# A post-LN attention and FFN kernel: the v and gate-logit products with high and low weights side by side, their ranges added by ScalarE and VectorE

### Which function is being tuned?

```python
# x: (16, 256, 256) float32, D = 64, 3 memories, FFN width 1024
q = x @ Wq
gate = softmax(x @ Wg, axis=-1)
for i in range(3):
    k, v = x @ Wk[i], x @ Wv[i]
    w = decay_i ** max(s - t - 1, 0) * (s > t)          # constant mask
    scores = einsum('btd,bsd->bts', q, k) * w
    blended += gate[..., i:i + 1] * einsum('bts,bsd->btd', scores, v)
x = layernorm(x + blended @ Wo * out_scale)
h = silu(x @ w_gate) * (x @ w_up)
h_sparse = the two of each four neighbours of h that are largest in magnitude, the others 0
x = layernorm(x + h_sparse @ w_down)
```

### Which lines change?

In the turns 1 to 6 the product of a token tile is laid out anew. The high and the low weights lie side by side in one tile, so that the high tokens are multiplied with both by one matmul of 392 columns; the low tokens are multiplied with the high weights into the first 196 columns of the same bank. Before, it was three matmuls of 196 columns. A tile now takes 392 columns of a bank, so each bank holds one tile at a time: tiles 0 and 1 follow the first gate_up unit, tiles 2 and 3 the second, each after its bank was read out. ScalarE copies the right range (tokens x low weights) to v_sb, VectorE adds the left range to it. Both lists of work are changed in their order: on ScalarE the copies stand behind silu(c,0,0) and behind hs_high(p,1,1), on VectorE two additions stand behind the first select and two behind the first hs_low, and times_up(c,0,1) stands ahead of the second hs_low. The opening's two v products keep their form.

```diff
@@ -63,8 +63,8 @@
         wo_s = sil_all[:, 1, 0:V]
         wqk_h = sb("wqk_h", [P, KT, 4 * D], F32R)
         wqk_l = sb("wqk_l", [P, KT, 4 * D], F32R)
-        wvg_h = sb("wvg_h", [P, KT, VG], F32R)
-        wvg_l = sb("wvg_l", [P, KT, VG], F32R)
+        wvg = sb("wvg", [P, KT, 2, VG], F32R)
+        wvg_h, wvg_l = wvg[:, :, 0], wvg[:, :, 1]
         wo_h = sb("wo_h", [P, V], F32R)
         wo_l = sb("wo_l", [P, V], F32R)
         wgu_h = sb("wgu_h", [P, NG, 2, KT, GRP * P], F32R)
@@ -151,6 +151,7 @@
         qk_done, qk_hi, qk_lo = sem("qk_done"), sem("qk_hi"), sem("qk_lo")
         stacked_q0, stacked_12 = sem("stacked_q0"), sem("stacked_12")
         v_done, v_ready = sem("v_done"), sem("v_ready")
+        wide_done, low_v_ready, wide_ready = sem("wide_done"), sem("low_v_ready"), sem("wide_ready")
         zmax_ready, gate_step, gates_ready = sem("zmax_ready"), sem("gate_step"), sem("gates_ready")
         s_done, masked, av_done = sem("s_done"), sem("masked"), sem("av_done")
         gated_done, bl_step, blended = sem("gated_done"), sem("bl_step"), sem("blended")
@@ -454,6 +455,11 @@
                     act.wait_ge(v_done, n * PAIRS + k + 1)
                     high(v_sb[:, 2 * k:2 * k + 2], banks[k][:, 0:2 * VG].rearrange("p (t v) -> p t v", t=2), v_ready)
 
+            def low_v_copy(n, tiles):
+                for t in tiles:
+                    act.wait_ge(wide_done, (n - 2) * NT + t + 1)
+                    act.activation(v_sb[:, t], ps_a[t % 2][:, VG:2 * VG], ACT.Copy).then_inc(low_v_ready, 1)
+
             def bl_high(n):
                 act.wait_ge(blended, n * CB + CB)
                 high(blhl[:, :, 0], bl[:], bl_hi)
@@ -517,10 +523,11 @@
             def turn(c, turn_more=True):
                 p, n = c - 1, c + 1
                 silu(c, 0, 0)
+                low_v_copy(n, (0, 1))
                 hs_high(p, 1, 0)
                 hs_high(p, 1, 1)
+                low_v_copy(n, (2, 3))
                 magnitude(c, 0, 0)
-                v_copy(n)
                 silu(c, 0, 1)
                 magnitude(c, 0, 1)
                 silu(c, 0, 2)
@@ -628,7 +635,7 @@
             xT_high(0, (1,))
             twice_high(1)
             act.wait_ge(wvg_in, 16)
-            high(wvg_h[:].rearrange("p k d -> p (k d)"), wvg_raw, whi)
+            high(wvg_h, wvg_raw.rearrange("p (k d) -> p k d", k=KT), whi)
             part_high(0, ps_u[0])
             part_high(1, ps_u[1])
             v_copy(0, ps_y, (0,))
@@ -687,8 +694,15 @@
                 else:
                     low(qdup[:, 1], bank[:], qdup[:, 0], part_lo)
 
+            def v_add(n, t):
+                dve.wait_ge(low_v_ready, (n - 2) * NT + t + 1)
+                dve.tensor_tensor(v_sb[:, t], ps_a[t % 2][:, 0:VG], v_sb[:, t], ALU.add).then_inc(wide_ready, 1)
+
             def gate_max(n):
-                dve.wait_ge(v_ready, n * PAIRS + PAIRS)
+                if n < 2:
+                    dve.wait_ge(v_ready, n * PAIRS + PAIRS)
+                else:
+                    dve.wait_ge(wide_ready, (n - 2) * NT + NT)
                 dve.tensor_reduce(zmax[:], v_sb[:, :, NK * D:NK * D + NK], mybir.AxisListType.X,
                                   ALU.max).then_inc(zmax_ready, 1)
 
@@ -806,11 +820,15 @@
             def turn(c, turn_more=True):
                 p, n = c - 1, c + 1
                 select(p, 1, 0)
+                v_add(n, 0)
+                v_add(n, 1)
                 select(p, 1, 1)
                 times_up(c, 0, 0)
                 hs_low(p, 1, 0)
+                v_add(n, 2)
+                v_add(n, 3)
+                times_up(c, 0, 1)
                 hs_low(p, 1, 1)
-                times_up(c, 0, 1)
                 gate_max(n)
                 mask(n, 0)
                 times_up(c, 0, 2)
@@ -962,7 +980,7 @@
             xT_low(0, (1,))
             twice_low(1)
             dve.wait_ge(whi, 1)
-            low(wvg_l[:].rearrange("p k d -> p (k d)"), wvg_raw, wvg_h[:].rearrange("p k d -> p (k d)"), wlo)
+            low(wvg_l, wvg_raw.rearrange("p (k d) -> p k d", k=KT), wvg_h, wlo)
             part_low(0, ps_u[0])
             part_low(1, ps_u[1])
             dve.wait_ge(mask_in, 32)
@@ -1064,12 +1082,27 @@
                                                (wvg_h[:, k], wvg_l[:, k]), k == 0, k == KT - 1)
                     mm.then_inc(v_done, 1)
 
+            def wide_v(n, tiles):
+                for t in tiles:
+                    cols = slice(t * P, (t + 1) * P)
+                    if t >= 2:
+                        pe.wait_ge(wide_ready, (n - 2) * NT + t - 1)
+                    for k in range(KT):
+                        pe.matmul(ps_a[t % 2][:, 0:2 * VG], xT_h[:, k, cols], wvg[:, k].rearrange("p a d -> p (a d)"),
+                                  start=(k == 0), stop=False, skip_group_check=True)
+                        mm = pe.matmul(ps_a[t % 2][:, 0:VG], xT_l[:, k, cols], wvg_h[:, k], start=False,
+                                       stop=(k == KT - 1), skip_group_check=True)
+                    mm.then_inc(wide_done, 1)
+
             def scores(n, u, bank=ps_a[0], behind=1):
                 b, k = u // NK, u % NK
                 if n == 0:
                     pe.wait_ge(part_lo, min(u + 2, 1 + NK))
                 elif u == 0:
-                    pe.wait_ge(v_ready, n * PAIRS + 1)
+                    if n >= 2:
+                        pe.wait_ge(wide_ready, (n - 2) * NT + 3)
+                    else:
+                        pe.wait_ge(v_ready, n * PAIRS + 1)
                     pe.wait_ge(stacked_q0, n * 64)
                 elif u == 1:
                     pe.wait_ge(stacked_12, n * 64)
@@ -1085,7 +1118,10 @@
                 b, k = u // NK, u % NK
                 pe.wait_ge(masked, n * HEADS + u + 1)
                 if u == 0:
-                    pe.wait_ge(v_ready, n * PAIRS + PAIRS)
+                    if n >= 2:
+                        pe.wait_ge(wide_ready, (n - 2) * NT + NT)
+                    else:
+                        pe.wait_ge(v_ready, n * PAIRS + PAIRS)
                 if u == NK and bank_used:
                     pe.wait_ge(gated_done, n * CB + 1)
                 def vals(s):
@@ -1171,8 +1207,10 @@
                 p, n = c - 1, c + 1
                 first_gate_up(c, True)
                 if not last:
-                    v(n)
+                    wide_v(n, (0, 1))
                 gate_up(c, 0, 1)
+                if not last:
+                    wide_v(n, (2, 3))
                 gate_up(c, 0, 2, True, None if last else lambda: scores(n, 0))
                 if not last:
                     retrieve(n, 0)
```

### What does the profiler show before the change?

The page is one execution under the profiler, slowest core; times in us unless marked ns, Lnnn a source line. Parts: engine busy times, 40 slices in busy tenths (PEclk is TensorE's granted clock), DMA queues, the critical chain, the costliest instruction groups (busy, mean ns, idle before and its releaser), DMA issues.

```text
span 430.4 us, 6618 instructions
## 1 busy us (share of the span) xinstructions
PE 402.8 (94%) x2499; PEld 357.0 (83%) x2503; DVE 323.7 (75%) x565; ACT 196.8 (46%) x401; POOL 142.9 (33%) x203
## 2 busy tenths in 40 slices
PE   6997997999999999999999999999999999899960
PEld 3887885889988898989989898989889898788960
DVE  2576359995888779796888679796888679579980
ACT  4531444742383507742383507642383506554334
POOL 2308300504271316405271316405271316431005
PEclk9997899899999999999999999999999999999995
DMA  2957000190016100360015200340015000100002
GB/s 97 319 134 222 0 0 2 51 256 11 2 50 152 68 2 0 88 184 1 2 49 126 96 2 0 93 129 2 2 49 123 0 2 0 50 0 2 1 2 97
DMA packets 19974, 26.53 MB, mean 62 GB/s; under 512 B 2147, under 2 KB 15462, under 8 KB 19942
## 3 DMA queue, kind: packets, MB, share of 16 engines
q1 hardware_dynamic: 19654, 25.64, 20.6%
q10 hardware_dynamic: 288, 0.46, 0.3%
HBM read 12.72 MB, written 4.20 MB: 39 GB/s over the span
## 4 chain that ended last, share of the span: by engine, by line
PE 77%; DVE 12%; POOL 4%; ACT 3%; issue 2%; DMA 1%; POOLq 0%; SPq 0%; DVEq 0%; ACTq 0%
PE ps_g L1030 6%; PE ps_g L1032 6%; PE ps_g L1031 6%; PE ps_u L1030 6%; PE ps_y L1163 6%; PE ps_u L1032 6%; PE ps_u L1031 6%; PE ps_y L1164 5%; PE ps_y L1165 5%; PE ps_a L1080 4%; PE ps_a L1032 3%; PE ps_a L1031 3%; PE ps_a L1030 3%; PE ps_a L1098 2%; PE ps_a L1097 2%
## 5 line engine op out<-in xcount | busy, mean ns | idle before, releaser
L473 ACT ACTIVATE sil_all<-ps_g 128x512 f32<-128x512 f32 x64 | 37.9, 592 | 101.6 <-PE ps_g L1032 101.3
L1163 PE MATMUL ps_y<-wd_h,hs_h 128*128 128x256 f32 x224 | 65.7, 294 | 3.7 <-DVE hs_l L664 3.7
L765 DVE TENSOR_TENSOR h_all<-sil_all,ps_u 128x512 f32<-128x512 f32 x64 | 43.8, 684 | 28.5 <-PE ps_u L1032 24.5
L1164 PE MATMUL ps_y<-wd_l,hs_h 128*128 128x256 f32 x224 | 63.6, 284 | 0.0
L1165 PE MATMUL ps_y<-wd_h,hs_l 128*128 128x256 f32 x224 | 63.5, 283 | 0.0
L479 ACT ACTIVATE habs<-h_all 128x512 f32<-128x512 f32 x64 | 40.0, 626 | 31.4 <-DVE h_all L765 29.1
L1030 PE MATMUL ps_g<-x1T_h,wgu_h 128*128 128x512 f32 x128 | 52.1, 407 | 0.0
L1030 PE MATMUL ps_u<-x1T_h,wgu_h 128*128 128x512 f32 x128 | 50.8, 397 | 0.0
L1032 PE MATMUL ps_g<-x1T_h,wgu_l 128*128 128x512 f32 x128 | 50.6, 395 | 0.0
L1032 PE MATMUL ps_u<-x1T_h,wgu_l 128*128 128x512 f32 x128 | 50.5, 394 | 0.0
L1031 PE MATMUL ps_u<-x1T_l,wgu_h 128*128 128x512 f32 x128 | 50.5, 394 | 0.0
(11 more groups left out here) (204 smaller groups left out, 997.6 us busy)
## 6 DMA issues: line engine op xcount, KB each, us to landing
xT_in<-in_x_t SPq DMA_DIRECT2D x16, 256.0 KB, 4.3
xin<-in_x SPq DMA_DIRECT2D x8, 512.0 KB, 4.0
qdup<-qk SPq DMA_DIRECT2D x14, 256.0 KB, 3.9
kst<-k SPq DMA_DIRECT2D x28, 128.0 KB, 2.8
out_y<-x SPq DMA_DIRECT2D x7, 512.0 KB, 2.9
h_all<-in_w_gu SPq DMA_DIRECT2D x4, 512.0 KB, 8.4
kst<-qk SPq DMA_DIRECT2D x14, 128.0 KB, 3.8
x<-in_w_down SPq DMA_DIRECT2D x1, 512.0 KB, 4.7
```

Source lines behind the costliest of these rows:

```text
L473: act.activation(sil[m % 2], ps_g[m % 2][:], ACT.Silu).then_inc(sil_ready, 1)
L765: dve.tensor_tensor(h[g][:, m], sil[m % 2], ps_u[m % 2][:], ALU.mult).then_inc(h_ready, 1)
L1163: pe.matmul(dst, hs_h[g][:, m, cols], wd_h[:, g, j], start=opens, stop=False, skip_group_check=True)
L1164: pe.matmul(dst, hs_h[g][:, m, cols], wd_l[:, g, j], start=False, stop=False, skip_group_check=True)
```

### What were the times without the change?

| what | value |
|---|---|
| time, median of 3 (lowest, highest) | 433.59 us (432.05, 435.57) |
| the profiled execution: its time, its span | 432.21 us, 430.4 us |
| TensorE matmuls busy (x2499) | 402.8 us, 94% of the span |
| VectorE busy (x565) | 323.7 us, 75% |
| ScalarE busy (x401) | 196.8 us, 46% |
| GpSimd busy (x203) | 142.9 us, 33% |
| TensorE, VectorE, ScalarE busy from 189 to 237 us (one turn) | 48.00, 38.57, 22.94 us |
| mean granted TensorE clock | 0.977 of full speed; 1.00 from 93 to 381 us |
| one gate_up unit, 12 matmuls of 512 columns, in turn 3 | 189.04 to 191.84 us |
| VectorE: mask, 128x384 from PSUM; times_up, 128x512 from PSUM | 554 ns; 684 ns |
| VectorE: one hs_low or select, 128x1024 | 1.15 to 1.22 us |

### What was predicted before the run?

TensorE was taken as the bound, with VectorE just as tight before the first mask; waits of 5 x 1.45 to 1.6 + 0.6, about 8 us on 433.6, gave 441.5 us, range 437.4 to 445.3.

### Faster or slower?

New time over old: 1.0144, so slower.

The changed kernel takes 440.34 us (median of 6 runs, 436.24 to 441.48), the kernel before 433.48 us beside it. The ratio over the runs is 1.0144, 95% interval 1.0111 to 1.0177: about 6.2 us slower (the two medians lie 6.9 us apart). The profiled execution of the changed kernel took 439.41 us, its span is 437.6 us.

What follows compares the result with a forecast made beforehand.

Steps and rivals of the forecast that it cites:

- TensorE is the bound there, without a break.: In the turns the change acts on, TensorE is busy without a break from 93 to 333 us.
- Eight products of 392 and eight of 196 columns save 0.35 us of a turn.: TensorE's v products of a turn: 2.3 us in place of 2.66, 2.1 us in six turns if nobody is waited for.
- VectorE has 0.1 us of slack before the mask.: VectorE's first mask ends at 194.74, TensorE fetches sw for the first retrieve at 194.87: slack about 0.1 us.
- Four additions cost 1.2 us.: VectorE before the first mask: four 196-column additions from PSUM, about 0.3 us each with the usual overlap, 1.2 us together.
- The mask comes 1.6 us later, as silu ends late and hs_low now stands behind it.: Silu ends near 194.0 behind four copies and a late hs_high; product, moved hs_low, gate_max and mask end near 196.3.
- The 0.35 us is lost inside the wait.: TensorE waits at the reuse of its banks and the first retrieve, so the 0.35 us saved on v is lost there.
- Turn 1 loses 0.6 us, the other five 1.45 to 1.6 each, 8 us in sum.: First changed turn loses about 0.6 us, as VectorE idles 0.7 us before its mask; five others 1.45 to 1.6 each.
- The strongest way to the other side: Additions fit VectorE's order, the first mask comes in time, TensorE keeps its 2.1 us: 431.5 us.

### Why was the prediction right, and where its sizes were off?

The forecast was 441.5 us (437.4 to 445.3), slower by over 1%; the measured time is 440.34 us, a ratio of 1.0144.

The main cause, shown by experiment: VectorE's list from the end of one turn to the first mask of the next was already as long as TensorE's work over the same stretch. The change put four additions of 0.27 us each into it. It also moved an hs_low of 1.13 us (the low part of the sparse h of the chunk before) behind times_up(c,0,1), the product with silu's result, for which VectorE has to wait until ScalarE has done silu. The first mask then came 1.35 us later, and TensorE waited for it: a turn grew from 48.30 to 49.45 us. Moving only that hs_low behind the mask, with everything else of the change in place, brought a turn to 48.37 us and the kernel to 432.4 us (ratio to before 0.9974, interval 0.9952 to 0.9997).

**"TensorE is the bound there, without a break."** Right: from 93 to 333 us the kernel before had 48.00 us busy in each 48, and its weight loads no idle time between 93 and 341 us. The same move of hs_low in the kernel before changed nothing (48.30 us a turn).

**"Eight products of 392 and eight of 196 columns save 0.35 us of a turn."** Right: 2.28 us in place of 2.66 in the stream, and 0.35 us of a turn (47.95 us) in the run without additions and with hs_low behind the mask, where VectorE gave no wait. A straight line between the two measured widths gives 0.19 us for a 392-column product and not the 0.18 of the forecast; together with the narrow one behind it, it measured 0.285 us, for 0.29 in the forecast. The Trainium skill, TensorE: Matmul & The Clock Gate, section "LDWEIGHTS (loading the stationary operand)", puts a weight load of P columns at about P / 1.2 ns. For 128 columns that is 107 ns, an estimate from the page's formula. The trace agrees in so far as the 196-column products of before followed each other every 111 ns, and the 64-column ones of retrieve about as fast (195.27 to 195.49 for two); behind a 392-column product a 196-column one took 0.10 us. Of three products that each bring their own weights, one could be made twice as wide for 0.18 us in place of the 0.22 of two.

**"VectorE has 0.1 us of slack before the mask."** The mechanism was right, the size off. Between the mask's end (194.74) and the retrieve's weight load (194.87) there were 0.13 us. But the load itself ran 0.23 us ahead of its matmul (195.10), and that lead is slack too. Some 0.05 us pass between mask and load even where the load waits (198.65 to 198.70 in the changed kernel), so the slack was about 0.31 us. Where only four unused additions were put into the kernel before, the mask came 1.00 us later and the retrieve's first matmul 0.70. (The turn grew by 0.65 us there; TensorE's own pace was faster in that kernel, 48.04 us for its turn 1 without a wait, and against that a turn grew by 0.91.) The Trainium skill, TensorE: Matmul & The Clock Gate, says in the section "Step-by-step: what each phase is for" that TensorE may pull a weight load ahead of running matmuls while matmuls stay in order, which is what these rows look like.

**"Four additions cost 1.2 us."** They cost 1.08: 0.35 us in a row of the timeline, but the next instruction of VectorE starts 0.27 us after each.

**"The mask comes 1.6 us later, as silu ends late and hs_low now stands behind it."** It came 1.35 us later. Silu was forecast to end 7.6 us after v's first matmul (194.0 against 186.38); it ended 7.3 us after it (196.25 against 188.94). What held it up is the second hs_high ahead of it on ScalarE, which waits for the second select, and that select the additions had moved back; the copies of v between that hs_high and silu take 0.43 us, where those of before took 0.75. That hs_low behind times_up costs time was right: put back ahead of it, a turn was 49.06 us in the one execution of that kernel, 0.39 less. With the additions left out and the new order kept, it was 48.92, still 0.62 above before, since VectorE stood still for 0.84 us waiting for silu. So neither the additions nor the order explains the 1.15 us alone. The mask's 1.35 us are the additions' 1.08 and the 0.38 us that pass before times_up(c,0,1), less 0.11 us that the kernel before lost at the same place.

**"The 0.35 us is lost inside the wait."** Right: the changed kernel is through with its products 0.38 us earlier, and the retrieve still starts 9.76 us after v's first matmul, 8.72 before, since it waits for the mask. The kernel before did not wait there.

**"Turn 1 loses 0.6 us, the other five 1.45 to 1.6 each, 8 us in sum."** Turn 1 lost 0.48, the others 1.15 to 1.20, 6.3 us in sum. The mis-sized terms are the mask's delay (1.35, not 1.6) and the slack (0.31, not 0.1). About 0.1 us went the other way: from the first retrieve's first matmul to the next gate_up unit it takes 1.18 us after the wait (198.70 to 199.88), 1.08 us without one (195.10 to 196.18). So 1.35 - 0.31 + 0.10 gives 1.14 us, and 1.15 were measured. In turn 1 the moved hs_low was the whole loss: the turn was 48.78 us with and without the additions, and 48.03 with hs_low put back ahead of times_up(c,0,1).

The strongest way to the other side, additions that fit in and leave 431.5 us, did not come about. One line of VectorE's list further down, hs_low behind the mask, brought the first mask in time and the kernel to 432.4 us, but not the saving of the products: a turn was 48.37 us, and 47.95 with the additions left out as well. The additions also stand ahead of times_up(c,0,0), which frees the banks of the third gate_up unit, and ahead of the scores. TensorE waited 0.40 and 0.19 us there with the additions, and not at all without them.

### What carries over to other kernels?

An engine at 75% busy can be the one that sets the time in one stretch of each turn. Before work is moved onto it, follow its list from the last release to the hand-over that the bound engine waits for, and count both idle times and order: here 1.1 us of additions in a turn, with a changed order, cost 6 us over the kernel, and the kernel was back at the time of before once an instruction that nobody was waiting for (hs_low, 1.13 us) stood behind the hand-over. Even then the additions took back all that the products had saved (48.37 us for a turn, 47.95 without them, 48.30 before), at two earlier hand-overs of the same stretch. So every hand-over behind the new work counts, and not only the last. An instruction that must wait for another engine should have the work that is not urgent ahead of it, or behind what is urgent, and never in between.

### What did the runs show of the hardware that had not been expected?

Kernels with the same turn length to the hundredth differ by 3 us in their span, in the opening and in the end. The profiled executions of the kernel before and of the control, the kernel before with hs_low behind the mask (430.4 and 433.5 us), both have turns of 48.30 us. v of turn 1 starts at 89.55 in the one and at 90.79 in the other, and from v of turn 6 to the end it is 99.33 and 101.21 us. For the latter the granted clock gives a hint. Busy times of stretches near the end, of the kernel before and then of the control; columns: stretch, length, busy time and instructions of TensorE's matmuls, its weight loads, VectorE, ScalarE and GpSimd, granted clock, DMA share, GB/s.

```profile
355.00:385.00 30.00, 28.18 (x155) 24.02 (x154) 24.61 (x46) 17.54 (x39) 13.46 (x17) 1.00 0.05 18
```

```profile
355.00:385.00 30.00, 28.15 (x154) 24.49 (x153) 23.75 (x46) 16.27 (x36) 12.24 (x17) 0.94 0.05 18
373.00:376.00 3.00, 1.15 (x9) 1.15 (x10) 0.82 (x1) 1.39 (x3) 1.79 (x2) 0.94 0.00 0
376.00:379.00 3.00, 3.00 (x15) 2.90 (x15) 2.79 (x4) 0.74 (x2) 0.00 (x0) 0.50 0.00 0
```

In the control TensorE's matmuls stand still for 1.85 us up to 374.85, and from 376 to 379 us the granted clock is 0.50, the lower level (1.2 GHz of 2.4). In the kernel before they stand still for 1.82 us at the same point of the work, up to 373.60, and the clock stays at 1.00. A mean of 0.94 over 30 us is 1.8 us less than at full speed (an estimate from these rows), and 1.9 us is what the end takes longer. The other traces go the same way. The changed kernel without its additions and the one with the old order also have 0.94 from 355 to 385 us, and take 101.91 and 101.61 us from v of turn 6 to the end. The five traces with 1.00 there take 99.05 to 100.53. The change makes up at most 1.2 us of that. What decides whether the clock falls is open.

A second thing is the pace of TensorE in the kernel before with four unused additions: its turn 1, without a wait, took 48.04 us in place of 48.30 with the same products. The cause is open; that kernel also has two more tiles in SBUF.

An effect below 1% is therefore better read from the distance between two turns than from the whole time, and a turn without a wait in the same trace tells whether the pace itself has moved.
